# Context tiles normalised on ScalarE instead of VectorE, in a slot-attention and feed-forward kernel

**Trace summary.** The page is one execution under the profiler, slowest core; times in us unless marked ns, Lnnn a source line. Parts: engine busy times, 40 slices in busy tenths (PEclk is TensorE's granted clock), DMA queues, the critical chain, the costliest instruction groups (busy, mean ns, idle before and its releaser), DMA issues.

```text
span 1277.4 us, 36778 instructions
## 1 busy us (share of the span) xinstructions
PE 1123.1 (88%) x15529; PEld 897.4 (70%) x15529; DVE 1027.4 (80%) x2044; ACT 691.8 (54%) x1434; POOL 479.9 (38%) x475
## 2 busy tenths in 40 slices
PE   6975769898999999999999999999999999988654
PEld 2554748696868787878777787878696968675532
DVE  3779786868798989898898989797979797667454
ACT  1444766363747475655656565757474747343332
POOL 1222042535353535344443536262626353313110
PEclk9988879999999999999999999999999999999876
DMA  8344620211110202020202010101010110100000
GB/s 278 109 143 172 210 88 17 92 42 41 44 46 8 81 2 74 15 74 15 73 15 68 21 61 28 62 27 61 27 61 28 55 47 2 34 2 21 14 13 8
DMA packets 33422, 72.81 MB, mean 57 GB/s; under 512 B 2301, under 2 KB 2325, under 8 KB 32106
## 3 DMA queue, kind: packets, MB, share of 16 engines
q1 hardware_dynamic: 32704, 70.36, 16.5%
q10 hardware_dynamic: 554, 0.09, 0.0%
HBM read 67.13 MB, written 3.31 MB: 55 GB/s over the span
## 4 chain that ended last, share of the span: by engine, by line
PE 55%; DVE 28%; issue 6%; ACT 4%; POOL 3%; DMA 3%; ACTq 0%; DVEq 0%; SPq 0%; POOLq 0%
PE psum L612 9%; PE psum L749 8%; PE psum L604 6%; DVE st L850 6%; PE psum L725 6%; PE psum L812 4%; PE psum L820 4%; PE psum L734 4%; PE psum L762 4%; DVE state L863 4%; DVE state L1054 2%; DVE hat L856 2%; POOL st L1265 2%; DVE quant L1133 2%; PE psum L621 2%
## 5 line engine op out<-in xcount | busy, mean ns | idle before, releaser
L1265 POOL TENSOR_TENSOR st<-st,const 100x1 f32<-100x1 f32 x176 | 118.7, 677 | 205.4 <-DVE st L853 205.0
L1268 POOL TENSOR_TENSOR xbig<-xtmp,xbig 128x512 f16<-128x512 f32 (+1 forms) x96 | 131.0, 1372 | 91.2 <-ACT xbig L1230 91.2
L1289 POOL TENSOR_TENSOR e<-e,st 128x600 f32<-128x600 f32 x48 | 58.0, 1208 | 281.7 <-DVE st L1022 281.7
L612 PE MATMUL psum<-w_w,S 128*100 128x512 f16 x576 | 136.4, 383 | 20.9 <-ACT S L1226 19.8
L1201 ACT ACTIVATE S<-psum 128x400 f16<-128x400 f32 x96 | 48.4, 504 | 190.6 <-PE psum L621 188.8
L612 PE MATMUL psum<-w_M,S 128*100 128x512 f16 x576 | 133.9, 382 | 2.1 <-DVE w_w L922 2.1
L1210 ACT ACTIVATE e<-psum,st,const 128x100 f32<-128x100 f32 x288 | 121.0, 435 | 6.3 <-DVE st L1016 5.2
L604 PE MATMUL psum<-S,w_A 128*128 128x100 f16 x2304 | 115.9, 207 | 8.0 <-ACT S L1201 4.4
L725 PE MATMUL psum<-S,xbig 128*128 128x100 f16 x2304 | 115.0, 211 | 8.7 <-ACT S L1204 6.1
L604 PE MATMUL psum<-S,w_w 128*128 128x100 f16 x2304 | 119.0, 210 | 3.2 <-DVE w_w L922 1.7
L604 PEld LDWEIGHTS psum<-S,w_w 128*128 128x128 f16 x2304 | 111.7, 99 | 12.8 <-issue 5.7
(11 more groups left out here) (161 smaller groups left out, 2438.1 us busy)
## 6 DMA issues: line engine op xcount, KB each, us to landing
xbig<-in_ctx SPq DMA_DIRECT2D x16, 1280.0 KB
cond<-cond_b SPq DMA_DIRECT2D x48, 200.0 KB
hbuf<-in_L_ffn_w SPq DMA_DIRECT2D x8, 1024.0 KB, 5.0
row_fb<-in_L_ffn_w SPq DMA_DIRECT2D x8, 1024.0 KB, 5.1
noise_x<-in_x SPq DMA_DIRECT2D x16, 200.0 KB
ffx<-in_x SPq DMA_DIRECT2D x16, 200.0 KB
out_x<-ffx SPq DMA_DIRECT2D x16, 200.0 KB
xbig<-in_ctx SPq DMA_DIRECT2D x16, 164.0 KB
```

What stands on the lines that cost most here:

```text
L612: mm = pe.matmul(bank[0:K, :], s[:, c, :], W[w][:, a, c, :], start=(first and c == 0 and a == 0), stop=(not first and c == C - 1))
L1265: pool.tensor_tensor(dst[0:n, :], var, col(MHALF, n), ALU.pow).then_inc(sm[kind], 1)
L1268: return pool.tensor_tensor(dst, src, hi, ALU.subtract)
L1289: pool.tensor_tensor(x[:, :, :], x[:, :, :], rinv[l].unsqueeze(2).to_broadcast([P, NT, K]), ALU.mult).then_inc(sm[kind], 1)
```

**Starting point.**

- time, median of 3 (lowest to highest): 1275.55 us (1275.17 to 1275.85)
- the profiled execution: its time, its span: 1279.3 us, 1277.4 us
- busy: PE, DVE, ACT, POOL: 88%, 80%, 54%, 38% of the span
- chain that ended last: PE, DVE, issue, ACT: 55%, 28%, 6%, 4% of the span
- mean granted TensorE clock: 0.961

**Computes.**

```python
def _ln(x, g, b):
    mu = jnp.mean(x, axis=-1, keepdims=True)
    var = jnp.mean(jnp.square(x - mu), axis=-1, keepdims=True)
    return (x - mu) * jax.lax.rsqrt(var + LN_EPS) * g + b
...
x_in = _ln(x, lnkv_g, lnkv_b)                  # the context, (16, 722, 512)
k = x_in @ wk + bk
v = x_in @ wv + bv
slots = q_mu + jnp.exp(q_logsig) * noise       # noise: normalised x, (16, 100, 512)
for _ in range(T):                             # T = 3
    prev = slots
    q = _ln(slots, lnq_g, lnq_b) @ wq + bq
    logits = jnp.einsum('bnd,bkd->bnk', k, q) / scale
    attn = jax.nn.softmax(logits, axis=-1) + EPS_ATTN
    attn = attn / jnp.sum(attn, axis=1, keepdims=True)
    upd = jnp.einsum('bnk,bnd->bkd', attn, v)
    slots = upd @ wu + bu + prev
    h = _ln(slots, lnm_g, lnm_b) @ w1 + b1
    slots = jax.nn.gelu(h, approximate=False) @ w2 + b2 + slots
    slots = _ln(slots + x_cls[:, None, :], lnp_g, lnp_b)
...
x = x + slots
x = x + ffn(_layernorm(x))                     # 512 -> 2048 -> 512, quantised
```

**Modification.** The six normalisations of a batch move from VectorE to ScalarE. VectorE makes a bias, minus mean times reciprocal deviation, for all six tiles in one operation (`x_nb`); ScalarE computes scale times input plus bias. The places of the steps in `ORDER` stay.

```diff
-    x_mv, x_r = small(2 * NT), small(NT)
+    x_mv, x_r, x_nb = small(2 * NT), small(NT), small(NT)
...
 # VectorE
-            elif kind == "x_hat":
-                r = tile_rows(l)
+            elif kind == "x_hat" and l == 0:
+
                 after(dve, "x_r", 0, b)
-                if l >= 2:
-                    after(dve, "x_lo", l - 2, b)
-                else:
-                    after(dve, "x_lo", l + NT - 2, b - 1)
-                dve.tensor_scalar(xtmp[l % 2][0:r, 0:LAST], raw[b % NBUF][0:r, l, 0:LAST], x_mv[0:r, 2 * l:2 * l + 1],
-                                  x_r[0:r, l:l + 1], ALU.subtract, ALU.mult).then_inc(sm["x_hat"], 1)
+                after(dve, "x_hat", NT - 1, b - 1)
+                dve.scalar_tensor_tensor(out=x_nb, in0=x_mv[:, 0:2 * NT:2], scalar=-1.0, in1=x_r, op0=ALU.mult, op1=ALU.mult
+                                         ).then_inc(sm["x_nb"], 1)
...
 # ScalarE
+            elif kind == "x_hat":
+                r = tile_rows(l)
+                act.wait_ge(sm["x_nb"], b + 1)
+                if l >= 2:
+                    after(act, "x_lo", l - 2, b)
+                else:
+                    after(act, "x_lo", l + NT - 2, b - 1)
+                act.activation(xtmp[l % 2][0:r, 0:LAST], raw[b % NBUF][0:r, l, 0:LAST], ACT.Identity, bias=x_nb[0:r, l:l + 1],
+                               scale=x_r[0:r, l:l + 1]).then_inc(sm["x_hat"], 1)
             elif kind == "x_hi":
                 r = tile_rows(l)
                 after(act, "x_hat", l, b)
```

More of the change, by code:

```diff
@@ L467, in program @@
         cond_in0 cond_in1 ffnx_in out_done""".split()
-    inner = """ident zeros eps_set e_last_set vec_turned pool_chain dve_chain head_chain clip_low f_inv1 f_inv2""".split()
+    inner = """ident x_nb zeros eps_set e_last_set vec_turned pool_chain dve_chain head_chain clip_low f_inv1 f_inv2""".split()
     sm = {n: ctx.enter_context(nc.semaphore(n)) for n in loads + inner}
```

**Outcome.** Slower: a run takes 1.7% more time than it did.

The changed kernel takes 1297.57 us (median of 4, 1294.87 to 1299.93) against 1275.7 us before (median of 4, 1275.17 to 1277.41): a ratio of 1.0168, with a 95% interval of 1.0144 to 1.0193. The profiled execution took 1294.87 us, with a span of 1293.1 us.

The account below looks back on a forecast made before the run. VectorE and TensorE were taken to set the pace in turns, TensorE being the limit beyond its 3.2 us idle per batch. Saving some 1.2 us over about 14 batches, 17 us, gave 1258 us, between 1242 and 1277 us.

Parts of the forecast that it names:

- VectorE sets the pace in two stretches: 643.80 to 663.40 and 694.20 to 711.60 us, with the context normalisations: VectorE nearly always busy, TensorE idle 3.2 us per batch.
- Some 1.2 us per batch over 14 batches, 17 us: The share of TensorE's 3.2 us idle time per batch in the VectorE stretches that the forecast counted on saving.
- ScalarE is busy for only 10.24 and 8.04 us of the stretches: In the two VectorE stretches, ScalarE was taken to have room for six more operations, 3.8 us per batch.
- the scaled GELU output is at risk, behind the third tile: Rounds' second MLP product waits 1.0 us per batch for this output; the third context tile on ScalarE precedes it, 0.6 us or more.
- Operations of about the length of the cast, 0.63 us: The six normalisations ScalarE gets per batch, each about as long as its cast, 3.8 us per batch together.
- The cast no longer waits for VectorE: ScalarE's cast behind each normalisation loses its wait for VectorE, 13.8 us in nine batches.
- The way to the other side: ScalarE delays scaled output and query casts; TensorE waits about 1 us more in 16 batches, 1291 us; slower: chance 0.18.

**Why the prediction was wrong.**

The main cause: the normalisations of context tiles 0 and 1, and the wait for their biases, stand on ScalarE, which works in order, directly ahead of the GELU of round 1, and that GELU had no slack. The feed-forward's second product (L820) needs the PSUM bank that the GELU reads. With the change TensorE waits 15.8 us there, in eleven batches, by the changed kernel's trace (who waited for the GELU, L1219; total us, times):

```profile
  PE psum L820: 15.8, 11
```

In one of these batches the chain of work that ended last runs from VectorE's bias operation (L966) through ScalarE's queue to that product (start and length in us):

```profile
644.73 1.18 DVE st L966
...
648.36 0.49 ACT F L1219
648.85 0.14 issue
648.98 1.04 PE psum L820 x4
```

Compared by the starts of its products, TensorE falls behind the kernel before by 15.2 us in these eleven batches, by 6.5 us in two batches before the feed-forward starts (3.4 us of longer waits for the scaled GELU output, the rest at a lower granted clock after them) and by 3.7 us while the ternary weights are prepared: 25.4 us. Less some 10 us of relief, it makes the 1293.1 - 1277.4 = 15.7 us between the two profiled spans. With the normalisation left out on every engine, the span was 1277.4 - 1267.5 = 9.9 us shorter. With tiles 0 and 1 given back to VectorE the kernel took 1272.67 us, with these two alone on ScalarE 1301.22 us, and with their operations put behind the GELU in ScalarE's queue 1283.12 us.

How much of the loss in the eleven batches is the wait for the biases, and how much the two operations, no run took apart. An estimate from the trace: ScalarE idled 0.78 us (seven batches) or 1.05 us (four) until the biases were made and then worked without a gap up to the GELU's end, so 9.7 of the 15.2 us are the wait and the rest the operations.

Step by step:

- **VectorE sets the pace in two stretches, and TensorE's idle time there, 3.2 us per batch, is what its relief can give: the premise failed.** Busy for 18.90 of 19.60 us, VectorE was in the chain, but relieving it took hardly any of TensorE's listed waits away. With the normalisation left out on every engine TensorE still waited 9.6 us for the normalised slots and 8.9 us for the scaled GELU output from 400 to 1000 us, where it had waited 8.9 and 8.9 us. So VectorE's queue did not set these waits; that the lengths of the short steps from engine to engine set them is likely, and was not tested.
- **Some 1.2 us per batch over 14 batches, 17 us: mis-sized.** VectorE's relief alone, with nothing added to ScalarE, took the time from 1277.04 to 1269.25 us on the same chip: 7.8 us, about half a microsecond in each of 16 batches. Some 0.2 us of that, in eleven batches, came at the place of the loss: from the start of TensorE's products just ahead (L604) to that of L820 it took 2.15 us in place of 2.36 us.
- **ScalarE is busy for only 10.24 and 8.04 us of the stretches, and of its waiting work the scaled GELU output is at risk, behind the third tile: the wrong place, and a term put at nothing.** An average with room in it says nothing of the moment. With tiles 2 to 5 on ScalarE, the third tile ahead of that output among them, the kernel was 0.3% faster than before. That output was held up longer only in the two batches before the feed-forward starts. The place that mattered was the GELU ahead of it, behind the first two tiles, with 1.3 to 1.5 us per batch. The forecast looked among TensorE's waits of the kernel before, where that GELU could not be found: it ended just as its product could start, and left no row.
- **Operations of about the length of the cast, 0.63 us: they took 0.80 us,** 0.17 us more in each of the two that count. The Trainium skill, in "ScalarE: Activation LUTs", section "What ACT_TABLE_LOAD costs", has each pointer operand of scale or bias add about 93 ns to an activation; here it is 802 ns with both against 617 ns for the cast with none, 185 ns for two, and the trace agrees. No table load was added: ScalarE's instructions rose by 96, from 1434 to 1530, the normalisations themselves.
- **The cast no longer waits for VectorE: half true.** The wait moved to the normalisation, which stands in the same queue: ScalarE idled 21.4 us until the biases were made, up to 5.74 us at once, in the first batch. The next longest, 4.93 us, fell in the weights' preparation, with a copy that TensorE was waiting for behind it:

```profile
174.07 0.81 ACT L1231 ACTIVATE xtmp<-xbig,st 128x511 f32<-128x511 f32 x1 [4.93 <-DVE st L966]
174.79 1.00 ACT L1193 ACTIVATE fw<-psum 128x1024 fp8e4<-128x1024 bf16 x1
```

- **The way to the other side, ScalarE holding up what TensorE needs by about 1 us in each of 16 batches, 1291 us,** was the kind of thing that happened. It named the scaled output, the query casts and GpSimd's buffers; it was the GELU and VectorE's bias operation. GpSimd's buffers cost ScalarE 5.0 us in all.

**What to carry to other kernels.**

Before an operation is moved to an engine that works in order, go through what stands behind its new place in the queue, and look up for each when it ended and when its consumer began. Here a GELU that ended 0.14 us ahead of its consumer, no more than where the consumer does wait, showed in no list of waits, and all of its delay passed to that product. Count with the move what it makes the queue wait for: here by estimate about two thirds of the loss per batch was the wait for a small operation on another engine. Split a move by places: here four of six operations could go without a loss, and two brought the whole of it. A busy engine in the chain is worth what a run without its work shows (here 7.8 us for some 60 us of work), before anything is moved off it.

**What was not expected of the hardware.**

The bias operation on 128x6 elements took 1.22 us at the median in the changed kernel, and 0.14 us with tiles 0 and 1 on VectorE, where it is made later in the order. The two rows, of the changed kernel

```profile
L966 DVE SCALAR_TENSOR_TENSOR st<-st x16: 166/1224/1235, 42.3 to 1051.4; 128x6 f32<-128x6 f32 x16
```

and of the kernel with tiles 0 and 1 on VectorE:

```profile
L976 DVE SCALAR_TENSOR_TENSOR st<-st x16: 140/141/156, 49.1 to 1034.2; 128x6 f32<-128x6 f32 x16
```

In 13 of the changed kernel's 16 batches it runs beside GpSimd's addition of the condition and ends with it; in the other three nothing runs on GpSimd beside it, and it took 0.17 us. One of the 13 (VectorE, then GpSimd):

```profile
644.73 1.17 DVE L966 SCALAR_TENSOR_TENSOR st<-st 128x6 f32<-128x6 f32 x1
```

```profile
644.60 1.27 POOL L1300 TENSOR_TENSOR state<-state,cond 100x512 f32<-100x512 f32 x1
```

644.73 + 1.17 = 645.90 us and 644.60 + 1.27 = 645.87 us. The Trainium skill, in "SBUF — State Buffer", section "Summary: rules for kernel authors", has a VectorE operation with two SBUF inputs blocked until a GpSimd instruction that reads SBUF and was issued first has finished; the two ends agree with it. By estimate the bias operation was 1.17 - 0.14 = 1.03 us longer for it, nearly all of ScalarE's 1.05 us of idle time ahead of the first tile in this batch.
